# Expert stage's late back transposes, its second weights' high parts, and the last layer's transposes: other places in the queues

## The chip, the cores and the metric

One core of one Trainium2 chip runs the kernel. The metric is the device time of one execution in microseconds (us). Three timed runs of the kernel before are given by their median; the trace is that of one more execution, with the profiler on, and its own time is shown beside its span.

## What is computed

A stream `x` of 512 tokens by 512 features passes three blocks, each with a residual sum and a layer norm in front: a cross-attention over 8192 context rows, eight layers of linear attention with a feed-forward part, and a mixture of 64 small experts.

```python
x = x + xattn(ctx_1024, layernorm(x), ...)          # 8 heads of 64
x = x + attn_stack(layernorm(x), ...)               # 8 layers, feed-forward width 2048
x = x + ffn(layernorm(x), controller, f1, f2, bias) # experts

def ffn(x, controller, f1, f2, bias):
    grouped = x.reshape(..., -1, 16, 512)           # groups of 16 tokens
    logits = einsum('btd,des->btes', grouped, controller) + tie
    perm = (logits == max over the 16 tokens)       # one token a group for each expert
    sel = einsum('btd,btes->besd', grouped, perm)   # the chosen tokens
    inner = relu(einsum('besd,desf->besf', sel, f1) + bias)
    inter = einsum('besf,esfd->besd', inner, f2)
    return einsum('besd,btes->btd', inter, perm)    # back to the tokens
```

## The kernel before

All matrix products are made of 16-bit parts: an operand is split into a high part (ScalarE copies it to float16) and a low part (VectorE or GpSimd subtracts the high part, bfloat16), and `product3` (lines 67 to 69) sums three matmuls. Weights come as 12 chunks of 512 x 512 a layer through three stage buffers: SyncE's queue transfers a chunk (1024 KB) when the low part of the chunk that had the buffer is made, ScalarE makes its high part in four pieces, VectorE or GpSimd its low part. Each engine's instructions run in the order in which they are written, and semaphores tie the engines together. The order is written out by hand.

**Feed-forward end of a layer** (lines 1876 to 1885). For each of four token tiles t TensorE sums 16 groups f of three matmuls into one of two banks. Inside tile t, before group f = 10, it transposes tile t - 1's normalised result (`transposes`, line 1788) for what comes next. In the last layer (`last`) that next thing is the expert stage, and the input of these transposes is the outer layer norm of the final stream, so VectorE's work on tile t - 1 there is: bias (line 1431), the sum behind ScalarE's GELU (1436), norm (1416 to 1458), the sum into the stream (1640), and the second norm (`final_norm`, up to line 1483), with GpSimd's inverse roots (1369) between. Behind this VectorE has, in its order for tile t: four low parts of weights (1406), the transposed tile's low part (`low`, 1412), the row's low part (`row_low`, 1488), and then tile t's bias. ScalarE copies the transposed tile (1656) and the row (1661) for these.

**Expert stage** (`expert_phase`). Tokens are picked and gathered with a selection tensor `spread`. Then:

- Inner products (lines 2218 to 2231): 32 pairs of experts in four blocks b of eight, 12 matmuls a pair with 64 columns. The block's bias and relu are VectorE's (2084, 2088); ScalarE's copy (2145, shown as `xt_hi`) and VectorE's difference (2092) make the parts `in_hi` and `in_lo`.
- Back transposes n = 0 to 7 (`back_transposes`, line 2197): `spread` transposed, eight 128 x 128 transposes into one bank, which ScalarE empties (`back_copy`, line 2124). n = 0 to 3 go to `back_early` (the buffer `res`); n = 4 to 7, the late ones, go to `back_late`, which lies in `sel_hi` and so has to wait for all 32 inner products. Two banks serve all eight in turn; n = 0 to 3 stand in the middle of the blocks, n = 4 to 7 behind the last.
- Second weights: eight chunks m through two stage buffers. SyncE transfers chunk m + 2 when GpSimd has made chunk m's low part (line 2009); ScalarE's high parts (`weight_high`, line 2110) stand at fixed places of its order: 2 and 3 behind blocks 2 and 3, 4 to 7 behind quads 0, 2, 4 and 6. Chunks 4 to 7 go where the first weights lay.
- 16 quads q (lines 2267 to 2271): `expert_out(q)` makes `inter`; ScalarE's copy (2154, shown as `f_hi`) and VectorE's difference (2096, `f_lo`) make its parts; `give_back(q)` (line 2261) sums them to the tokens with the transposed selection as weights. TensorE's order is out(0), out(1), give(0), out(2), give(1) and so on. Quad q needs chunk q // 2.

ScalarE's order in this stage, before:

```python
for b in range(BLOCKS_OF_PAIRS):
    back_copy(b)
    act.wait_ge(inner_relu, b + 1)
    a.activation(in_hi[:, 8 * b:8 * b + 8, :], inner[b % 2], ACT.Copy).then_inc(in_hi_done, 1)
    if b >= 2:
        weight_high(b)
```

Of the kernel before, what the change touches and what calls it, by code (L numbers as in the profile page):

```python
# [8 lines left out]
F16 = mybir.dt.float16  # L9
# [6 lines left out]
TOK = 512  # L16
# [14 lines left out]
F2, KQVO, F1 = 0, 4, 8  # L31
# [1177 lines left out]
def layers_phase(k):  # L1209
    nc = k.nc  # L1210
    with ExitStack() as ctx:
# [9 lines left out]
        wt_hi, wt_lo = k.wt_hi, k.wt_lo  # L1221
# [99 lines left out]
        with nc.Block() as block:  # L1321
# [458 lines left out]
            def _(pe):  # L1780
# [10 lines left out]
                for t in range(TT):  # L1791
                    rows = slice(t * P, (t + 1) * P)
                    c = PAIRS - 1
# [9 lines left out]
                def body(l):  # L1803
                    last = is_last(l)
# [60 lines left out]
                    for j in range(4, 32):  # L1865
                        half, f = j // FT, j % FT
# [9 lines left out]
                    for t in range(TT):  # L1876
                        rows = slice(t * P, (t + 1) * P)
                        pe.wait_ge(tok_biased, 2 * TT * l + TT + t + 1)
                        pe.wait_ge(h_lo_done, 8 * l + (4 if t < 2 else 8))
                        for f in range(FT):  # L1880
                            if f == 10 and t:
                                transposes(m0 + TT + t - 1, t - 1, stream_event(t - 1) if last else None)
                            x = product3(t_, tok[t % 2][:], (h_hi[:, f, rows], h_lo[:, f, rows]),
                                         (wt_hi[:, F2 + f // 4, f % 4, :], wt_lo[:, F2 + f // 4, f % 4, :]),
                                         f == 0, f == FT - 1)
                        x.then_inc(tok_ready, 1)
# [11 lines left out]
EP = EX // 2  # L1898
QUADS = EX * GROUPS // P
# [4 lines left out]
def expert_phase(k):  # L1904
# [3 lines left out]
    BLOCKS_OF_PAIRS = EP // 8  # L1908
    with ExitStack() as ctx:
# [9 lines left out]
        wt_hi, wt_lo, f = k.wt_hi, k.wt_lo, k.res  # L1919
# [17 lines left out]
        sel_hi = sb("sel_hi", [P, CH, EP, TT, 2, TILE_GROUPS], F16)  # L1937
        sel_lo = sb("sel_lo", [P, CH, EP, TT, 2, TILE_GROUPS], BF16)
        back_early = f[:].rearrange("p t d -> p (t d)").bitcast(F16).rearrange("p (q t) -> p q t", t=TOK)
        back_late = sel_hi[:, 0:2].rearrange("p c e t s g -> p (c e t s g)").rearrange("p (q t) -> p q t", t=TOK)  # L1940
        inner = [k.stage[:, 2, n].rearrange("p (a n) -> p a n", a=8) for n in range(2)]

        in_hi = ft_hi[:].rearrange("p c n -> p (c n)").rearrange("p (a n) -> p a n", a=EP)
# [3 lines left out]
        work = [pb(f"e_work{n}", [P, D], F32) for n in range(4)]  # L1947
        outs = [pb(f"e_out{n}", [P, D], F32) for n in range(TT)]
        logit_bank, pick_bank, bias_bank, tp_bank = outs

        def back(q):
            return back_early[:, q, :] if q < QUADS // 2 else back_late[:, q - QUADS // 2, :]
# [29 lines left out]
        with nc.Block() as block:  # L1982
# [118 lines left out]
            @block.scalar  # L2101
            def _(act):
                a = nc.scalar

                def weight_high(m):
                    act.wait_ge(staged[m % 2], 16 * (m // 2 + 1))
                    if m >= 4:
                        act.wait_ge(inner_ready, 4 * (m - 3))
                    for n in range(4):
                        a.activation(wt_hi[:, slot(m), n, :], stage[m % 2][:, n, :], ACT.Copy).then_inc(w_hi, 1)  # L2110

                def pick_copy(part):
                    act.wait_ge(pick_ready, part + 1)
                    tiles = slice(0, LATE) if part == 0 else slice(LATE, TT)
                    a.activation(pick[:, tiles, :], pick_bank[:].bitcast(F16)[:, tiles.start * EX:tiles.stop * EX]
                                 .rearrange("p (t e) -> p t e", e=EX), ACT.Copy).then_inc(picks_done, 1)

                def back_copy(n):
                    act.wait_ge(back_ready, n + 1)
                    if n == QUADS // 4:  # L2120
                        act.wait_ge(inner_ready, EP)
                    dst = back_early if n < QUADS // 4 else back_late
                    at = 2 * n % (QUADS // 2)
                    a.activation(dst[:, at:at + 2, :], work[n % 2][:].bitcast(F16).rearrange("p (q t) -> p q t", q=2),
                                 ACT.Copy).then_inc(back_done, 1)

                act.wait_ge(k.c_in, 48)
                a.activation(ctl_hi[:], ctl[:], ACT.Copy).then_inc(ctl_hi_done, 1)
                weight_high(0)
                act.wait_ge(tp_ready, 1)  # L2130
                a.activation(ft_hi[:, :, tokens(1)], tp_bank[:].rearrange("p (c n) -> p c n", c=CH), ACT.Copy)\
                    .then_inc(ft_hi_done, 1)
                a.activation(f_hi[:, LATE, :], f[:, LATE, :], ACT.Copy).then_inc(fr_hi_done, 1)
                pick_copy(0)
                for n in range(TT * CH):
                    t, c = n // CH, n % CH
                    act.wait_ge(sel_ready, n + 1)
                    a.activation(sel_hi[:, c, :, t, :, :], packed(work[n % 4]), ACT.Copy).then_inc(sel_hi_done, 1)
                    if n == CH - 1:
                        pick_copy(1)  # L2140
                weight_high(1)
                for b in range(BLOCKS_OF_PAIRS):
                    back_copy(b)
                    act.wait_ge(inner_relu, b + 1)
                    a.activation(in_hi[:, 8 * b:8 * b + 8, :], inner[b % 2], ACT.Copy).then_inc(in_hi_done, 1)
                    if b >= 2:
                        weight_high(b)
                for n in range(QUADS // 4, QUADS // 2):
                    back_copy(n)
                for q in range(QUADS):  # L2150
                    act.wait_ge(inter_ready, q + 1)
                    if q >= 2:
                        act.wait_ge(given, q - 1)
                    a.activation(it_hi[q % 2], work[q % 2][:], ACT.Copy).then_inc(it_hi_done, 1)
                    if q % 2 == 0 and q < 8:
                        weight_high(4 + q // 2)

            @block.tensor
            def _(pe):
# [28 lines left out]
                def back_transposes(n):  # L2188
                    if n == 0:
                        pe.wait_ge(cleared, 2 * TT)  # L2190
                    if n >= 2:
                        pe.wait_ge(back_done, n - 1)
                    out = work[n % 2][:].bitcast(F16)
                    for h in range(2):
                        for t in range(TT):
                            q = 2 * n + h
                            x = t_.transpose(out[:, h * TOK + t * P:h * TOK + (t + 1) * P],  # L2197
                                             spread[:, t, q].rearrange("p a h b n -> p (a h b n)"), k.ident16[:])
                    x.then_inc(back_ready, 1)
# [18 lines left out]
                for b in range(BLOCKS_OF_PAIRS):  # L2218
                    if b >= 2:
                        pe.wait_ge(inner_biased, b - 1)  # L2220
                    for q in range(8 * b, 8 * b + 8):
                        if q % 8 == 4:
                            back_transposes(b)
                        out = work[2 + b % 2][:, (q % 8) * 2 * GROUPS:(q % 8 + 1) * 2 * GROUPS]
                        cols_ = slice((q % 4) * P, (q % 4 + 1) * P)
                        for c in range(CH):
                            x = product3(t_, out, (wt_hi[:, KQVO + q // 4, c, cols_], wt_lo[:, KQVO + q // 4, c, cols_]),
                                         (sel_hi[:, c, q].rearrange("p t s g -> p (t s g)"),
                                          sel_lo[:, c, q].rearrange("p t s g -> p (t s g)")),
                                         c == 0, c == CH - 1)  # L2230
                        x.then_inc(inner_ready, 1)
                for n in range(QUADS // 4, QUADS // 2):
                    back_transposes(n)

                def expert_out(q):

                    if q % 4 == 0:
# [14 lines left out]

                def give_back(q):

                    pe.wait_ge(it_lo_done, q + 1)
                    for part, it in enumerate((it_hi[q % 2], it_lo[q % 2])):
                        for turn in range(2):
                            for a in range(2):
                                t = 2 * a + turn
                                rows = slice(64 * a, 64 * a + 64)  # L2260
                                x = t_.matmul(outs[t][:], back(q)[rows, t * P:(t + 1) * P], it[rows, :],  # L2261
                                              start=q == 0 and part == 0,
                                              stop=q == QUADS - 1 and part == 1)
                    x.then_inc(out_ready if q == QUADS - 1 else given, 1)

                pe.wait_ge(back_done, QUADS // 2)
                for q in range(QUADS + 1):
                    if q < QUADS:
                        expert_out(q)
# [136 lines left out]
```

## Time and profile before

| | before |
|---|---|
| median of 3 timed runs | 2247.3 us (2246.72 to 2250.22) |
| the profiled execution's own time | 2242.1 us |
| its span | 2240.3 us |
| TensorE matmul busy | 2137.8 us (95%) |
| VectorE busy | 1634.0 us (73%) |
| ScalarE busy | 1099.4 us (49%) |
| GpSimd busy | 1007.1 us (45%) |
| transfers | 252.75 MB, mean 113 GB/s |

Times of rows count from the start of the span. A busy share is an average over stages of which each has its own limit. The page's 40 slices are 56 us long; the last layer's feed-forward part and the expert stage fill a little over the last two. A row of the order of time gives start and duration, engine, source line, operation, output and inputs, and in brackets the time that the engine idled ahead of it with what ended that. Successive matmuls overlap, so a matmul of 0.38 us can start every 0.216. Names follow the buffers: `f_hi`, `f_lo`, `xt_hi`, `sel_hi`, `res` and `stage` are used again by the expert stage for other things.

### The profile page before, as it was taken

How to read it: one execution, taken by the hardware profiler on the slowest of the kernel's cores; microseconds unless marked ns; L12 is line 12 of the kernel's file. 1: busy time of each engine (PE TensorE's matmuls, PEld its weight loads, DVE VectorE, ACT ScalarE, POOL GpSimd, SP SyncE). 2: the span in 40 equal slices, each digit the busy share in tenths (PEclk: the TensorE clock that was granted, in tenths of full speed). 3: DMA queues.
4: the chain of work that ended last, by engine and by line, in shares of the span. 5: the costliest groups of instructions: out<-in, count | busy, mean ns of one | idle time of the engine just before them, and what ended most of it. 6: DMA issues, size and time to landing. Idle time of an engine off the chain costs nothing. (4 is left out here: it accounts for less than half of the span.)

```text
span 2240.3 us, 37675 instructions
## 1 busy us (share of the span) xinstructions
PE 2137.8 (95%) x12744; PEld 1082.2 (48%) x12843; DVE 1634.0 (73%) x2360; ACT 1099.4 (49%) x1722; POOL 1007.1 (45%) x706
## 2 busy tenths in 40 slices
PE   5899999999999999999899999999999999999976
PEld 2444444433333333323475665757566575756633
DVE  6687777669989999999675756667575766757563
ACT  4123333334444444555464746656464665646545
POOL 0245555459999999878221302122130222213044
PEclk9999999999999999999899999999999999999988
DMA  3354554433223223332323332332333333233313
GB/s 118 129 171 162 175 193 161 149 117 94 85 85 96 87 85 92 117 101 75 125 81 120 94 131 86 132 123 77 118 99 124 93 132 123 76 115 103 117 40 112
DMA packets 159854, 252.75 MB, mean 113 GB/s; under 512 B 11506, under 2 KB 63986, under 8 KB 159730
## 3 DMA queue, kind: packets, MB, share of 16 engines
q1 hardware_dynamic: 159730, 250.96, 34.8%
q8 instruction: 94, 1.54, 0.3%
q14 instruction: 30, 0.25, 0.0%
HBM read 211.73 MB, written 36.70 MB: 111 GB/s over the span
## 5 line engine op out<-in xcount | busy, mean ns | idle before, releaser
L1369 POOL TENSOR_TENSOR l_rstd<-l_var_eps,neg_half 128x1 f32<-128x1 f32 x71 | 66.6, 938 | 832.7 <-DVE l_var_eps L1423 832.7
L67 PE MATMUL scores<-xt_hi,wt_hi 128*128 128x256 f16 (+3 forms) x1568 | 413.4, 275 | 9.7 <-DVE xt_lo L1412 4.3
L69 PE MATMUL scores<-xt_hi,wt_lo 128*128 128x256 f16 (+3 forms) x1568 | 413.1, 275 | 0.4
L68 PE MATMUL scores<-xt_lo,wt_hi 128*128 128x256 bf16 (+3 forms) x1560 | 410.6, 275 | 0.0
L901 DVE TENSOR_REDUCE pmax<-mx 128x1024 f32 (+1 forms) x196 | 240.1, 1225 | 35.4 <-PE mx L1079 21.8
L69 PE MATMUL l_tok<-wt_hi,h_lo 128*128 128x512 f16 x576 | 218.8, 380 | 1.7
L1652 ACT ACTIVATE wt_hi<-stage 128x512 f16<-128x512 f32 x384 | 213.6, 615 | 8.3 <-DMA stage<-in_L_attn_Wf 8.2
L1092 PE MATMUL scores<-q_hi,res 128*128 128x512 f16 x544 | 209.6, 385 | 6.0 <-ACT f_hi L1010 3.3
L1093 PE MATMUL scores<-q_lo,res 65*128 65x512 f16 x544 | 208.6, 383 | 0.0
L67 PE MATMUL l_tok<-wt_hi,h_hi 128*128 128x512 f16 x512 | 194.8, 380 | 0.0
L68 PE MATMUL l_tok<-wt_lo,h_hi 128*128 128x512 bf16 x480 | 182.6, 380 | 0.0
L67 PEld LDWEIGHTS scores<-xt_hi,wt_hi 128*128 128x128 f16 x1568 | 153.7, 98 | 54.9 <-issue 16.6
L69 PEld LDWEIGHTS scores<-xt_hi,wt_lo 128*128 128x128 bf16 x1568 | 153.8, 98 | 37.9 <-issue 1.0
L68 PEld LDWEIGHTS scores<-xt_lo,wt_hi 128*128 128x128 f16 x1568 | 153.7, 98 | 37.5 <-issue 0.8
L1380 POOL TENSOR_TENSOR wt_lo<-stage,wt_hi 128x512 bf16<-128x512 f32 x128 | 162.8, 1304 | 14.6 <-DVE res L1458 8.0
L1406 DVE TENSOR_TENSOR wt_lo<-stage,wt_hi 128x512 bf16<-128x512 f32 x256 | 161.4, 685 | 0.0
L1665 ACT ACTIVATE pre<-pre 128x512 f32<-128x512 f32 x64 | 40.3, 629 | 187.4 <-DVE pre L1431 187.4
L1010 ACT ACTIVATE xt_hi<-scores 128x1024 f32<-128x1024 f32 x68 | 69.6, 1023 | 119.1 <-PE scores L1093 118.8
L564 DVE SCALAR_TENSOR_TENSOR h_lo<-c_pj,kv_bias_cols,tab 128x512 f32<-128x512 f32 x128 | 90.2, 747 | 47.4 <-PE c_pj L69 47.4
L1010 ACT ACTIVATE f_hi<-scores 128x1024 f32<-128x1024 f32 x68 | 69.5, 1023 | 100.9 <-PE scores L1093 97.8
L634 ACT ACTIVATE wt_lo<-c_pj 128x512 f32<-128x512 f32 x64 | 38.2, 597 | 159.8 <-PE c_pj L69 159.8
L1092 PEld LDWEIGHTS scores<-q_hi,res 128*128 128x128 f16 x544 | 53.3, 98 | 110.5 <-issue 33.4
(323 smaller groups left out, 4844.1 us busy)
## 6 DMA issues: line engine op xcount, KB each, us to landing
stage<-in_L_attn_Wf SPq DMA_DIRECT2D x60, 1024.0 KB, 5.2
keys<-wt_hi SPq DMA_DIRECT2D x136, 128.0 KB
res<-keys SPq DMA_DIRECT2D x68, 256.0 KB, 3.3
vb<-values SPq DMA_DIRECT2D x68, 256.0 KB, 5.7
stage<-in_ctx SPq DMA_DIRECT2D x16, 1024.0 KB, 10.2
values<-wt_lo SPq DMA_DIRECT2D x16, 1024.0 KB
stage<-in_L_ffn_f SPq DMA_DIRECT2D x16, 1024.0 KB, 5.3
res<-keys SPq DMA_DIRECT2D x68, 128.0 KB, 5.3
```

Source lines behind the costliest of these rows:

```text
L67: pe.matmul(out, lh, rh, start=first, stop=False, **kw)
L68: pe.matmul(out, lh, rl, start=False, stop=False, **kw)
L69: return pe.matmul(out, ll, rh, start=False, stop=last, **kw)
L564: v.scalar_tensor_tensor(out=out, in0=pj[tile][:], scalar=k.bias_cols[:, tile:tile + 1], in1=tab[u][:, trig, :], op0=ALU.add, op1=ALU.mult ...
L901: v.tensor_reduce(maxima[:, :, bass.ds(j * MAX_COLS + max_column(q, x), 1)], mx[:], AX_X, ALU.max)\
L1010: a.activation(probs[j][:], sc[j % 2][:], ACT.Exp).then_inc(exp_done, 1)
L1092: t_.matmul(out, ka[slot][:, s, cols], k.q_hi[:, 2 * p + s, :], start=True, stop=False)
L1093: m = t_.matmul(out, kh[slot][0:HD + 1, s, cols], k.q_lo[:, 2 * p + s, :], start=False, stop=True)
L1369: g.tensor_tensor(rstd[:, t:t + 1], var_eps[:, t:t + 1], k.neg_half[:, 0:1], ALU.pow).then_inc(rstd_done, 1)
L1380: g.tensor_tensor(wt_lo[:, c, n, :], stage[stage_of(c)][:, n, :], wt_hi[:, c, n, :], ALU.subtract).then_inc(w_lo_pool, 1)
L1406: v.tensor_tensor(wt_lo[:, slot, n, :], stage[st][:, n, :], wt_hi[:, slot, n, :], ALU.subtract).then_inc(w_lo_dve, 1)
L1652: a.activation(wt_hi[:, slot, n, :], stage[st][:, n, :], ACT.Copy).then_inc(w_hi, 1)
```

## The change

In the last layer alone the transposes stand before group 13 instead of 10. In the expert stage, late transposes go to four banks of their own (those of the picks, the logits, the bias and the transposed tile, which the sums of the quads use later), n = 2, 3, 4 in block 2 and n = 5, 6, 7 in block 3; `back_late` lies in two weight slots whose inner products are the 24th and earlier; two late copies stand ahead of block 3's copy; the high parts of chunks 2, 3 and 4 stand behind blocks 1, 2 and 3, those of 5, 6 and 7 behind quads 0, 2 and 4; and TensorE waits for the selections quad by quad instead of for all of them.

```diff
@@ layers_phase, tensor
-                            if f == 10 and t:
+                            if f == (13 if last else 10) and t:
                                 transposes(m0 + TT + t - 1, t - 1, stream_event(t - 1) if last else None)
@@ expert_phase
-        back_late = sel_hi[:, 0:2].rearrange("p c e t s g -> p (c e t s g)").rearrange("p (q t) -> p q t", t=TOK)
+        back_late = wt_hi[:, KQVO + 4:KQVO + 6].rearrange("p a c n -> p (a c) n")
+        back_bank = [work[n % 2] for n in range(QUADS // 4)] + outs
@@ scalar
                 def back_copy(n):
                     act.wait_ge(back_ready, n + 1)
                     if n == QUADS // 4:
-                        act.wait_ge(inner_ready, EP)
+                        act.wait_ge(inner_ready, EP - 8)
-                    a.activation(..., work[n % 2][:].bitcast(F16)..., ACT.Copy)
+                    a.activation(..., back_bank[n][:].bitcast(F16)..., ACT.Copy)
...
                 for b in range(BLOCKS_OF_PAIRS):
                     back_copy(b)
+                    if b == BLOCKS_OF_PAIRS - 1:
+                        back_copy(b + 1)
+                        back_copy(b + 2)
                     act.wait_ge(inner_relu, b + 1)
                     a.activation(in_hi[:, 8 * b:8 * b + 8, :], inner[b % 2], ACT.Copy).then_inc(in_hi_done, 1)
-                    if b >= 2:
-                        weight_high(b)
-                for n in range(QUADS // 4, QUADS // 2):
+                    if b >= 1:
+                        weight_high(b + 1)
+                for n in range(QUADS // 4 + 2, QUADS // 2):
                     back_copy(n)
                 for q in range(QUADS):
...
-                    if q % 2 == 0 and q < 8:
-                        weight_high(4 + q // 2)
+                    if q % 2 == 0 and q < 6:
+                        weight_high(5 + q // 2)
@@ tensor
                 def back_transposes(n):
...
-                    if n >= 2:
+                    if 2 <= n < QUADS // 4:
                         pe.wait_ge(back_done, n - 1)
-                    out = work[n % 2][:].bitcast(F16)
+                    if n == QUADS // 4:
+                        pe.wait_ge(picks_done, 2)
+                        pe.wait_ge(ft_lo_done, 1)
+                        pe.wait_ge(bias_done, 1)
+                        pe.wait_ge(logits_done, 2)
+                    out = back_bank[n][:].bitcast(F16)
...
                         if q % 8 == 4:
-                            back_transposes(b)
+                            for n in ((0,), (1,), (2, 3, 4), (5, 6, 7))[b]:
+                                back_transposes(n)
...
-                for n in range(QUADS // 4, QUADS // 2):
-                    back_transposes(n)
...
                 def give_back(q):
+                    pe.wait_ge(back_done, q // 2 + 1)
                     pe.wait_ge(it_lo_done, q + 1)
...
-                pe.wait_ge(back_done, QUADS // 2)
+                pe.wait_ge(back_done, QUADS // 4)
```

## Rows read from the trace of the kernel before

**Rows 1.** Stretches, three tiles: start:end, length, engines' busy us (count), PEclk, DMA share, GB/s

```profile
2107.10:2120.20 13.10, 10.98 (x53) 5.07 (x52) 9.70 (x18) 3.82 (x7) 1.54 (x2) 1.00 0.20 57
2120.20:2135.00 14.80, 12.69 (x52) 5.51 (x52) 9.70 (x19) 3.83 (x7) 1.53 (x2) 0.88 0.34 114
2135.00:2148.10 13.10, 10.92 (x51) 4.89 (x50) 9.72 (x19) 3.82 (x7) 1.54 (x2) 1.00 0.05 18
```

**Rows 2.** Order of time, TensorE, last layer: tile 1, and one matmul of tile 2

```profile
2106.95 0.38 PE L67 MATMUL l_tok<-wt_hi,h_hi 128*128 128x512 f16 x1
...
2113.20 0.38 PE L69 MATMUL l_tok<-wt_hi,h_lo 128*128 128x512 f16 x1
2115.66 0.66 PE L1788 MATMUL l_tp<-ident,res 128*128 128x128 f32 x4 [2.07 <-DVE res L1483]
...
2129.28 0.63 PE L67 MATMUL l_tok<-wt_hi,h_hi 128*128 128x512 f16 x1
```

**Rows 3.** Order of time, VectorE, last layer, tiles 1 to 3

```profile
2107.15 0.69 DVE L1431 TENSOR_TENSOR pre<-l_tok,bc_ff 128x512 f32<-128x512 f32 x1 [3.93 <-PE l_tok L69]
...
2115.05 0.55 DVE L1483 TENSOR_SCALAR res<-x_sb,l_mv,l_rstd 128x512 f32<-128x512 f32 x1 [0.66 <-POOL l_rstd L1369]
...
2118.52 0.68 DVE L1488 TENSOR_TENSOR f_lo<-res,f_hi 128x512 bf16<-128x512 f32 x1
2120.23 0.69 DVE L1431 TENSOR_TENSOR pre<-l_tok,bc_ff 128x512 f32<-128x512 f32 x1 [1.03 <-PE l_tok L69]
...
2135.00 0.69 DVE L1431 TENSOR_TENSOR pre<-l_tok,bc_ff 128x512 f32<-128x512 f32 x1 [2.71 <-PE l_tok L69]
...
2148.08 0.69 DVE L1431 TENSOR_TENSOR pre<-l_tok,bc_ff 128x512 f32<-128x512 f32 x1 [1.03 <-PE l_tok L69]
```

**Rows 4.** The chain that ended last, expert stage: start, us, engine and line

```profile
2190.07 4.05 POOL wt_lo L2009 x4
...
2195.43 4.49 POOL wt_lo L2009 x4
...
2199.93 5.82 DMA stage<-in_L_ffn_f
...
2206.95 4.51 POOL wt_lo L2009 x4
...
2211.47 5.30 DMA stage<-in_L_ffn_f
```

**Rows 5.** Order of time, ScalarE, expert stage

```profile
2184.65 0.63 ACT L2145 ACTIVATE xt_hi<-stage 128x512 f16<-128x512 f32 x1 [1.36 <-DVE stage L2088]
...
2189.31 2.17 ACT L2110 ACTIVATE wt_hi<-stage 128x512 f16<-128x512 f32 x4
...
2212.36 2.19 ACT L2110 ACTIVATE wt_hi<-stage 128x512 f16<-128x512 f32 x4 [2.96 <-DMA stage<-in_L_ffn_f]
...
2216.80 2.19 ACT L2110 ACTIVATE wt_hi<-stage 128x512 f16<-128x512 f32 x4 [1.28 <-DMA stage<-in_L_ffn_f]
```

**Rows 6.** Order of time, TensorE, expert stage

```profile
2185.28 0.61 PE L2197 MATMUL e_work<-ident,spread 128*128 128x128 f16 x8
2185.72 0.19 PE L67 MATMUL e_work<-sel_hi,wt_hi 128*128 128x64 f16 x1
...
2196.59 1.95 PE L2197 MATMUL e_work<-ident,spread 128*128 128x128 f16 x16 [3.52 <-ACT sel_hi L2124]
...
2220.25 0.60 PE L2261 MATMUL e_out<-f_hi,res 64*128 64x512 f16 x4 [0.87 <-DVE f_lo L2096]
...
2232.50 0.60 PE L2261 MATMUL e_out<-f_hi,sel_hi 64*128 64x512 f16 x4
```

**Rows 7.** Line 2088: operation xcount, ns min/median/max, first and last start us

```profile
L2088 DVE SCALAR_TENSOR_TENSOR stage<-stage,cst x4: 692/936/1601, 2180.1 to 2191.7; 128x512 f32<-128x512 f32 x4
```

**Rows 8.** The page's transfer issues: output<-input, queue, count, KB each, median us to landing

```profile
stage<-in_ctx SPq DMA_DIRECT2D x16, 1024.0 KB, 10.2
```

More of the change, by code:

```diff
@@ L2120, in back_copy @@
                     if n == QUADS // 4:
-                        act.wait_ge(inner_ready, EP)
+                        act.wait_ge(inner_ready, EP - 8)
                     dst = back_early if n < QUADS // 4 else back_late
                     at = 2 * n % (QUADS // 2)
-                    a.activation(dst[:, at:at + 2, :], work[n % 2][:].bitcast(F16).rearrange("p (q t) -> p q t", q=2),
+                    a.activation(dst[:, at:at + 2, :], back_bank[n][:].bitcast(F16).rearrange("p (q t) -> p q t", q=2),
                                  ACT.Copy).then_inc(back_done, 1)
```

## The prediction

> **What bounds the kernel now.** The page comes first: TensorE is busy 95% of the span at clock 9 in nearly every slice, and only the last two slices fall to 7 and 6 tenths busy. Both edits lie there or just ahead, so I read the last 140 us alone. The table of stretches shows three tiles of the last layer at 13.1, 14.8 and 13.1 us, with TensorE busy 11 to 12.7 us in each and a granted clock of 0.88 in the middle one [rows 1]. TensorE's order of time says what is missing: in tile 1, 30 matmuls start between 2106.95 and 2113.20, 0.216 us apart, so the last of them leaves the array free at 2113.42; then nothing until the transposes at 2115.66, with 2.07 us counted idle [rows 2]. What they wait for is VectorE's normalised tile, 8.45 us after its bias addition began (2107.15 to 2115.60) [rows 3]. The same wait stands in tiles 2 and 3, three in all, and in tile 2 the matmuls behind it take 0.63 us instead of 0.38, the lower clock level of 1.2 GHz [rows 2].
>
> In the expert stage the chain of waits runs through neither TensorE nor VectorE, but through the second weight matrix: a chunk's low part on GpSimd (4.49 us), then the transfer for which that frees the stage (5.82), then high part, low part (4.51), transfer (5.30) and high part again [rows 4]. ScalarE takes the high parts in a fixed order and stands 2.96 us for chunk 6 and 1.28 for chunk 7, and every quad's own copy queues behind them [rows 5]. From the pickup at 2220.25 on TensorE has no stall up to the last quad: the give-back of quad 7 starts there, that of quad 14 at 2232.50, so 1.75 us a quad [rows 6].
>
> **Part one, transposes three groups later (line 1881, last layer alone).** Three groups are nine matmuls of 0.216: 1.94 us. In tiles 1 to 3 they move from behind the wait to in front of it; nothing is added, and no other layer changes. In tile 1 TensorE now comes to the transposes at 2113.42 + 1.94 = 2115.36 instead of 2113.42, still 0.3 us before their input is there, so they start at 2115.66 as before, and only nine instead of eighteen matmuls follow the four transposes (0.66 us). By TensorE alone tile 1 would end 1.94 us sooner. But VectorE is next: behind the normalised tile it has four weight low parts, then the transposed tile's low part, then the row's, which starts at 2118.52 and takes 0.68, and only then the next bias addition [rows 3]. That one idled 1.03 us for TensorE before, and can now start at about 2119.2 instead of 2120.23. So a tile's period becomes VectorE's own, 2107.15 to 2119.2 = 12.05 us, where it was 13.08, and TensorE keeps about 1.1 us of its wait in tiles 2 and 3, because it now starts its tiles ahead of VectorE. In tile 2 the period was 14.77 (2120.23 to 2135.00): the extra 1.7 is the stretch at half clock (0.88 granted over 14.8 us lacks 1.8 us) [rows 1]. With waits of 0.1 to 1.1 instead of 2.1 us I expect the clock to stay up. Before: 2107.15 to 2148.08, 40.93 us; after: 3 x 12.05 = 36.15. **4.8 us** saved; 3.1 if a half-clock stretch comes anyway. From there to the expert stage all hangs on VectorE's chain, so all of it arrives at the end. The cover of the later transposes is the 9 matmuls behind them (1.94 us) against VectorE's 3.6 us from 2115.6 to 2119.2: TensorE would end its tile last only if they took double.
>
> **Part two, expert stage.** *What moves on TensorE:* late transposes 4 to 7 came after the inner products, each waiting for ScalarE to empty one of two banks (the last pair, at 2196.59, idled 3.52 us [rows 6]). They now go to four other banks among the inner products of blocks 2 and 3, eight transposes each, 0.44 us by the spacing at 2185.28 to 2185.72 [rows 6]. That delays the end of block 2 by 0.9 us and that of block 3 by 1.8; block 3's products are not wanted until quad 12, and block 2's delay only moves VectorE's bias for it from 2187.32 to 2188.2. The new waits of transposes 4 (picks, logits, bias, low part) were fulfilled 15 us earlier and cost nothing. *What moves on ScalarE:* chunk 2's high part goes from 2189.31 to right behind the block 1 copy that starts at 2184.65 and takes 0.63 [rows 5], thus to 2185.2, and its stage is loaded by then: 4.1 us sooner. Behind it queue early copy 2 (1 us), which nobody waits for yet, and the block 2 copy. GpSimd follows: low part of chunk 2 from 2185.8, at the 5.36 us that it took before (2190.07 to 2195.43) [rows 4] until 2191.2; chunk 3's high part starts at 2190.3 behind the block 2 copy, so its low part runs without a gap, 2191.2 to 2195.7. Transfer of chunk 5, 5.82: 2201.5. Meanwhile chunk 4 has landed near 2196.6, and ScalarE, which by then has made early copy 3, late copies 4 and 5 and the block 3 copy, takes its high part to 2198.8, late copies 6 and 7 (1 us each) to 2200.7, quad 0's copy to 2201.3 and chunk 5 at 2201.5. Low part of chunk 5: 2202.2 to 2206.7; transfer of chunk 7, 5.30: 2212.0. Its high part is done at 2214.2, where it was done at 2218.99: the weight chain is **4.8 us sooner**.
>
> But the change also takes chunk 5, 6 and 7 at quads 0, 2 and 4, where they stood at 2, 4 and 6. ScalarE takes its instructions in order, so chunk 7's wait now stands before quad 5 and not before quad 7. Quad 5's copy (0.6) and its low part (0.7) put its give-back at 2215.5, with 9 more to quad 14 instead of 7: 2215.5 + 9 x 1.75 = 2231.25 against 2232.50. Of 4.8 us two quads (3.5) are given back: **1.3 us** remain. Bounds: with the low part of chunk 2 at 4.5 us and no other delay, 2.2; from the other side, if VectorE and GpSimd hold each other up, below zero, as a rival below works out. I take 1.3, nearest to the row of 5.36. TensorE has nothing to give to quads 2 to 5 at that time; at half clock behind the idle before quad 0 it still is ahead of ScalarE, since chunk 6 keeps ScalarE until about 2209.
>
> The trace shows VectorE's two-input operation (line 2088) at 0.692 us alone and at 1.601 at most, where GpSimd makes low parts [rows 7]. The Trainium skill, SBUF — State Buffer, section "SBUF: two separate sides", says that such an operation and a GpSimd operation hold a shared port pair exclusively, the later one blocked for the whole instruction. This speaks against the change, which puts GpSimd's low parts beside the block 2 operations that ran alone; the row agrees with it.
>
> **Sum.** 4.8 + 1.3 = 6.1 us from the profiled execution's own 2242.1: 2236.0. The timed runs' median is 5.2 above that execution, and I carry the difference over: **2241.2 us**.
>
> **Rivals.** (a) *Expert stage gives nothing.* If VectorE's two operations of block 2 are each held up by 0.91 (1.601 less 0.692), chunk 3's high part starts 1.8 us later, its low part 1.5 later, and so everything behind: 1.3 - 1.5 is -0.2. Also if the waits before quads 0, 2 and 4 cost as much as the chain gains. Sum 4.6, 2242.7. For: rows 7. Against: the median of the four operations there is 0.936, a third of that delay, though two of them ran beside low parts. (b) *The clock gives nothing back*: another half-clock stretch, or none in the timed runs of before, so that part one is 3.1: sum 4.4, 2242.9. For: only one of three equal waits was followed by a lower clock, so this is chance; against: each wait gets shorter. (c) *Slower: landings.* Chunks 4 to 7 are now asked of ScalarE before quads 0 to 5, so a late landing stalls everything. The context's transfers of the same size took 10.2 us to land in the median [rows 8], chunk 7's 5.30 [rows 4]. Two such transfers lie in a row (5, then 7): at 10.2 each the chain is 9.8 later, the expert stage 8.5 slower and the kernel 3.7 slower, 2251.0. It turns to slower from 8.4 us a landing (6.1 over two). Against: chunks 5 and 7 landed in 5.82 and 5.30 beside much the same work [rows 4]. (d) *The edit doesn't do what it says*: VectorE and not TensorE may already bound the tiles of the last layer, and part one gives 0. The 1.03 us that the bias addition idled for TensorE speak against it [rows 3]; with part two alone, 2246.0.
>
> **How the numbers follow.** Forecast 0.52 (2239.0 to 2242.8 by the bounds of part two and a microsecond of difference between runs), (a) 0.19, (b) 0.19, (c) 0.05, (d) 0.05. A measurement of this kernel can tell 0.2%, 4.5 us, from no change, so faster means below 2242.8: nearly all of the forecast, and some 0.45 of (a) and (b), which lie on that line: 0.62. Same: the rest of them and (d), 0.32. Slower: (c) and what I have not seen, 0.06. The range takes in the forecast with 2.2 in the expert stage and a second microsecond below, and (a) and (b) with as much above: 2237.5 to 2245.5.
>
> **What would show it.** Right: in the last layer the three transposes idle about 0.1, 1 and 1 us, VectorE's bias additions stand 12.05 apart with no idle time for TensorE before them, and the clock there is 1.00; in the expert stage the high parts start near 2185, 2190, 2197, 2202, 2207 and 2212 less 4.8, ScalarE waits for transfers at chunks 6 and 7, and the give-backs run without a gap from quad 5 on. Wrong: bias additions 13 apart; a gap in front of a later quad than 5; chunk 7's high part less than 3.5 us sooner against the start of the stage, which makes part two a loss.

## The result and the profile after

The changed kernel runs in 2239.89 us (median of 7 runs, 2237.49 to 2240.74), the kernel before beside it in 2246.93 (7 runs, 2243.55 to 2250.22). The ratio is 0.9975 (95% interval 0.9966 to 0.9984): 5.6 us faster, 3.6 to 7.6; 6.1 were forecast. (The medians lie 7.0 apart; where a gain is given with an interval, it is worked out from the ratio.) Run once more beside the experiments, it gave 2239.03 against 2244.17, ratio 0.9980 (0.9971 to 0.9989), 4.5 us (2.5 to 6.5). Rivals (a) with 4.6 and (b) with 4.4 lie in both intervals, so the times alone don't decide between them and the forecast; the profiles have to.

The two profiled executions differ by 1.8 us only (2242.1 and 2240.27), since the one of after reached the last layer's feed-forward part later: tile 0's bias addition began at 2110.59, in the one before at 2107.15 [rows 3], 3.4 us apart in code that is the same. The first feed-forward bias addition of all layers is already 3.2 apart (1193.6 against 1190.4), so this comes from the stages before the layers. From tile 0's bias addition to the end it is 2107.15 to 2240.3 = 133.2 us before and 2110.59 to 2238.5 = 127.9 after: 5.2 us.

Last layer, the stretches of tiles 1 to 3 (start:end, length, engines' busy us, granted clock, DMA share, GB/s), against rows 1:

```profile
2110.50:2122.50 12.00, 11.88 (x58) 5.45 (x56) 9.56 (x18) 3.83 (x7) 1.53 (x2) 1.00 0.17 54
2122.50:2134.50 12.00, 11.06 (x54) 5.09 (x52) 9.65 (x19) 3.82 (x7) 1.53 (x2) 1.00 0.29 89
2134.50:2146.50 12.00, 10.17 (x49) 4.50 (x46) 9.65 (x20) 3.82 (x7) 1.53 (x2) 1.00 0.25 87
```

The same tiles, TensorE's transposes in order of time, against rows 2:

```profile
2119.09 0.66 PE L1788 MATMUL l_tp<-ident,res 128*128 128x128 f32 x4
...
2131.05 0.66 PE L1788 MATMUL l_tp<-ident,res 128*128 128x128 f32 x4 [0.94 <-DVE res L1483]
...
2143.01 0.66 PE L1788 MATMUL l_tp<-ident,res 128*128 128x128 f32 x4 [0.94 <-DVE res L1483]
```

And VectorE, against rows 3:

```profile
2110.59 0.69 DVE L1431 TENSOR_TENSOR pre<-l_tok,bc_ff 128x512 f32<-128x512 f32 x1 [3.93 <-PE l_tok L69]
...
2121.96 0.68 DVE L1488 TENSOR_TENSOR f_lo<-res,f_hi 128x512 bf16<-128x512 f32 x1
2122.56 0.68 DVE L1431 TENSOR_TENSOR pre<-l_tok,bc_ff 128x512 f32<-128x512 f32 x1
...
2134.52 0.68 DVE L1431 TENSOR_TENSOR pre<-l_tok,bc_ff 128x512 f32<-128x512 f32 x1
...
2146.47 0.68 DVE L1431 TENSOR_TENSOR pre<-l_tok,bc_ff 128x512 f32<-128x512 f32 x1
```

The bias additions stand 11.97, 11.96 and 11.95 us apart and carry no idle time any more: the row's low part at 2121.96 runs straight into the next. TensorE waits 0, 0.94 and 0.94 us where it waited 2.06 or 2.07 three times, and the clock is 1.00 throughout. 40.93 us became 35.88.

Expert stage, the chain that ended last, against rows 4:

```profile
2184.83 4.06 POOL wt_lo L2010 x4
...
2190.21 5.40 POOL wt_lo L2010 x4
2195.63 5.24 DMA stage<-in_L_ffn_f
...
2201.66 4.50 POOL wt_lo L2010 x4
2206.18 5.10 DMA stage<-in_L_ffn_f
```

ScalarE in order of time, against rows 5 (the wt_hi lines are the high parts of chunks 2, 4, 5, 6, 7):

```profile
2183.53 0.63 ACT L2149 ACTIVATE xt_hi<-stage 128x512 f16<-128x512 f32 x1 [1.26 <-DVE stage L2089]
2184.07 2.18 ACT L2111 ACTIVATE wt_hi<-stage 128x512 f16<-128x512 f32 x4
...
2195.42 2.19 ACT L2111 ACTIVATE wt_hi<-stage 128x512 f16<-128x512 f32 x4 [1.77 <-DMA stage<-in_L_ffn_f]
...
2200.89 2.19 ACT L2111 ACTIVATE wt_hi<-stage 128x512 f16<-128x512 f32 x4 [0.97 <-DMA stage<-in_L_ffn_f]
...
2205.91 2.19 ACT L2111 ACTIVATE wt_hi<-stage 128x512 f16<-128x512 f32 x4 [1.14 <-DMA stage<-in_L_ffn_f]
...
2211.30 2.19 ACT L2111 ACTIVATE wt_hi<-stage 128x512 f16<-128x512 f32 x4 [2.22 <-DMA stage<-in_L_ffn_f]
```

TensorE's give-backs of quads 0, 5 and 14, against rows 6:

```profile
2200.78 1.04 PE L2269 MATMUL e_out<-f_hi,res 64*128 64x512 f16 x4 [7.92 <-DVE f_lo L2097]
...
2214.84 0.61 PE L2269 MATMUL e_out<-f_hi,res 64*128 64x512 f16 x4 [1.82 <-DVE f_lo L2097]
...
2230.60 0.60 PE L2269 MATMUL e_out<-f_hi,wt_hi 64*128 64x512 f16 x4
```

The stage is best measured from VectorE's first bias of the inner products (2179.39 before, 2178.84 after). Chunk 7's high part begins 37.41 us behind it before and 32.46 after, 4.95 sooner. The last gap is in front of quad 5 and no longer quad 7. The sum into the stream begins 55.72 us behind the first bias before (2235.11) and 54.46 after (2233.30): of the 4.95 only 1.26 arrives.

### The profile page after: what moved, and what is told of

It reads as the page before. It is cut to its first block and busy times, and to the rows that moved or that the text cites. A ratio compares the mean times of both kernels' runs of the same rounds, so it can differ in the third digit from the quotient of the medians.

```text
span 2238.5 us, 37792 instructions
## 1 busy us (share of the span) xinstructions
PE 2140.5 (96%) x12843; PEld 1082.2 (48%) x12843; DVE 1629.4 (73%) x2360; ACT 1098.9 (49%) x1722; POOL 1007.8 (45%) x706
## 5 line engine op out<-in xcount | busy, mean ns | idle before, releaser
L68 PE MATMUL l_tok<-wt_lo,h_hi 128*128 128x512 bf16 x512 | 194.0, 379 | 0.0
```

The lines of the kernel that those rows point to most:

```text
L68: pe.matmul(out, lh, rl, start=False, stop=False, **kw)
```

## Experiments

> The changed kernel once more, as the measure for the others of this call. If parts one and two add up as they measured alone (4.7 and 0): 4 to 6 us faster than before, and from VectorE's first bias of the inner products to its sum into the stream 54 to 55 us.

"Period" is the distance of the last layer's bias additions in the profile, "stretch" the time from the first bias of the inner products to the sum into the stream. Each ratio is to the kernel before that was run beside it; its medians were 2244.59 us (beside last layer alone, expert stage alone, quads 0, 3, 6 and low parts in gaps), 2244.17 (changed, low parts and quads, transposes alone, high parts alone) and 2244.92 (halves, copies first). Periods and stretches are from one profile each.

| kernel | median us | ratio (95% interval) | periods us | stretch us |
|---|---|---|---|---|
| before | | | 13.08, 14.77, 13.08 | 55.72 |
| changed | 2239.03 | 0.9980 (0.9971 to 0.9989) | 11.98, 11.97, 11.97 | 54.21 |
| last layer alone | 2240.20 | 0.9979 (0.9970 to 0.9988) | 11.98, 11.96, 11.97 | 55.74 |
| expert stage alone | 2245.11 | 1.0001 (0.9991 to 1.0011) | 14.77, 14.75, 13.08 | 54.05 |
| quads 0, 3, 6 | 2238.76 | 0.9969 (0.9958 to 0.9979) | 11.98, 11.96, 11.97 | 52.55 |
| low parts in gaps | 2238.65 | 0.9974 (0.9963 to 0.9985) | 11.53, 11.51, 11.52 | 56.25 |
| low parts and quads | 2236.65 | 0.9970 (0.9959 to 0.9980) | 11.15, 11.14, 11.14 | 54.04 |
| transposes alone | 2240.29 | 0.9984 (0.9975 to 0.9993) | 11.98, 11.96, 11.97 | 56.00 |
| high parts alone | 2243.97 | 0.9994 (0.9984 to 1.0004) | 11.98, 11.96, 11.97 | 59.02 |
| halves | 2229.63 | 0.9938 (0.9924 to 0.9951) | 11.15, 11.14, 11.14 | 48.08 |
| copies first | 2231.24 | 0.9941 (0.9927 to 0.9954) | 11.15, 11.14, 11.14 | 51.57 |

**Each part alone.** The last layer's edit on the kernel before (shown), and the expert stage's edits without it:

```diff
-                            if f == 10 and t:
+                            if f == (13 if last else 10) and t:
```

> Of the change only the last layer's transposes in front of group 13; the expert stage as before. Theory (TensorE's wait hides behind nine matmuls until VectorE's own queue is the bound): bias additions (line 1431) of tiles 1 to 3 stand 12.0 us apart, VectorE idles 0 for TensorE there; 3.1 to 4.8 us faster than before, 4.8 where the run of before has a half-clock stretch in these tiles. Rival, the edit does nothing because VectorE bounded the tiles already: 0 us, period 13.1. Rival, TensorE bounds and gains all of 1.94 us a tile: 5.8 us, period 11.1.

> Of the change only the expert stage; the last layer's transposes in front of group 10 as before. Theory (the weight chain runs 4.8 us sooner, but chunk 7's wait stands two quads earlier, 3.5 us): 1.3 us faster than before, from VectorE's first bias of the inner products to its sum into the stream 54.5 us against 55.7. Rival, nothing is left of it: 0 us. Rival, the whole gain of the weight chain arrives: 4.8 us.

The last layer's edit alone is 4.7 us faster (0.0021 of 2244.59; 2.7 to 6.7), with the periods of the theory; by these (11.97 us, not 13.1 or 11.1) both its rivals fall. The expert stage alone is not to be told from no change: 0.2 us slower, from 2.0 faster to 2.5 slower. Its profile does show the stretch 1.67 us shorter, as forecast, and those of the changed kernel 1.26 and 1.51. But two runs below have the same code in this stage, and theirs took 55.27 us (groups 12, 15 and 11) and 56.25 (low parts in gaps). In the first, chunk 7's high part began 33.28 us behind the first bias, in the others at 32.06 to 32.68. In the second, TensorE ran at the lower clock behind its wait in front of quad 5 (order of time, quads 5 and 6):

```profile
2213.54 0.71 PE L2276 MATMUL e_out<-f_hi,res 64*128 64x512 f16 x4 [2.12 <-DVE f_lo L2104]
2216.46 1.02 PE L2276 MATMUL e_out<-f_hi,res 64*128 64x512 f16 x4
```

The granted clock was 0.57 in the 4 us from 2213.32. The old stage had the same behind its quad 5 with the last layer alone (0.57 in the 4 us from 2211.12), so its 55.74 holds such a loss too, and the 55.72 of before does not. In five profiles the new stage's stretch is thus from 1.67 us shorter than before to 0.53 longer, and timed runs don't resolve it: that part two by itself gains is not shown.

Time is lost ahead of this stretch as well. In this profile and the two of the changed kernel the part from the stage's first statistics to the first bias took 26.0 to 26.1 us, in the profiles of before and of the last layer alone 25.0 and 25.3; but it took 25.2 with transposes alone and with quads 0, 3, 6, whose code up to there is the changed kernel's. From the first statistics to the sum into the stream it was 80.72 us before, 80.54 and 80.23 in the changed kernel's two profiles and 80.05 here, so that 0.2 to 0.7 us is left of the gain. What differs is the granted clock. Stretches of the selection, 9 to 17 us behind the stage's first statistics (columns as for the last layer above); in the expert stage alone:

```profile
2168.05:2176.05 8.00, 7.50 (x21) 2.44 (x21) 5.28 (x10) 4.92 (x10) 5.96 (x10) 0.60 0.00 0
```

The same stretch with the last layer alone:

```profile
2158.84:2166.84 8.00, 7.12 (x23) 2.15 (x23) 6.01 (x12) 5.60 (x11) 6.51 (x12) 0.79 0.00 0
```

The second run of the changed kernel has 0.60 there too, before, transposes alone and quads 0, 3, 6 have 0.79; the first profile of the changed kernel lost its time just behind, with 0.79 in the last 8 us ahead of the first bias, where before has 1.00. So where the lower clock falls differs between profiles of the same code, and some 0.8 us of such a gain goes with it or stays. That the clock is the whole of the 0.8 was not tried by itself.

**Where VectorE's bound begins.** Transposes in front of another group in each of the three tiles:

```diff
-                            if f == (13 if last else 10) and t:
+                            if f == ((0, 12, 15, 11)[t] if last else 10) and t:
```

> The changed kernel with the last layer's transposes in front of group 12 in tile 1, 15 in tile 2 and 11 in tile 3. Theory (VectorE's queue bounds from group 12 on; behind transposes in front of 11 TensorE has 15 matmuls, 3.24 us, and is 0.4 late): periods of 12.0, 12.0 and 12.4 us. Rival (each group of three matmuls counts 0.65): 12.6, 10.7 and 13.3.

A single execution (2242.76 us): the periods are 11.98, 11.96 and 14.12. Groups 12 and 15 change nothing, as the theory has it; each group counting 0.65 falls. Group 11 was 1.7 us worse than expected. The transposes' row of tile 3 (TensorE in order of time) shows a wait of 2.77 us:

```profile
2143.28 0.66 PE L1788 MATMUL l_tp<-ident,res 128*128 128x128 f32 x4 [2.77 <-DVE res L1483]
```

And the stretch behind it, with a mean granted clock of 0.71, partly at the lower level:

```profile
2143.20:2149.00 5.80, 5.58 (x19) 2.28 (x19) 3.73 (x8) 1.11 (x2) 0.00 (x0) 0.71 0.00 0
```

**VectorE's queue.** Of the four weight low parts of a tile, two go into waits of the tile ahead:

```diff
-                        tile_norm(l, TT + t, bc_ff)
+                        tile_scale(TT + t, bc_ff)
+                        if last and t < TT - 1:
+                            f1_low(l, t + 1, 0)
+                        tile_shift(l, TT + t, bc_ff)
...
+                    f1_low(LAYERS - 1, t + 1, 1)
                     dve.wait_ge(rstd_done, stream_event(t) + 1)
```

> The changed kernel, with two of the four weight low parts that VectorE makes in front of the transposed tile's low part taken ahead, in the last layer, into two waits of tile t - 1 for GpSimd's inverse root (0.51 and 0.67 us). Theory (VectorE's queue, 12.0 us a tile, bounds the last layer's tiles since the change; TensorE needs 10.9): period 10.9 to 11.1, 2.5 to 3.3 us faster than the changed kernel. Rival (the normalised tile's chain or TensorE bounds, and VectorE's queue only fills a wait): period 12.0, no faster.

The period falls to 11.52, half of what was expected; timed, the run is not to be told from the changed kernel (0.9974 against 0.9975 and 0.9980). VectorE's queue is the bound, but the second low part costs something elsewhere: GpSimd's inverse root, 0.55 us in the changed kernel (at 2117.91), takes 0.93 beside it. Tile 1 in order of time, VectorE:

```profile
2117.74 0.15 DVE L1423 TENSOR_SCALAR l_var_eps<-l_mv 128x1 f32<-128x1 f32 x1
2117.81 0.68 DVE L1406 TENSOR_TENSOR wt_lo<-stage,wt_hi 128x512 bf16<-128x512 f32 x1
2118.93 0.55 DVE L1487 TENSOR_SCALAR res<-x_sb,l_mv,l_rstd 128x512 f32<-128x512 f32 x1 [0.44 <-POOL l_rstd L1369]
```

And GpSimd:

```profile
2117.97 0.93 POOL L1369 TENSOR_TENSOR l_rstd<-l_var_eps,neg_half 128x1 f32<-128x1 f32 x1 [2.92 <-DVE l_var_eps L1423]
```

GpSimd starts while the low part runs and ends 0.4 us late, and VectorE then idles 0.44 for it. The Trainium skill, SBUF — State Buffer, section "SBUF: two separate sides", says that a VectorE instruction with two SBUF inputs and a GpSimd instruction that reads SBUF take turns on a shared pair of ports, the later one blocked until the earlier ends. The trace agrees in direction, though a full block until 2118.49 would have made 1.07 of the 0.93. That the low part beside it lengthens the inverse root is shown by the run of low parts and quads; that the port is the reason is not.

**Quads 0, 3 and 6.** Only the places of the last three high parts:

```diff
-                    if q % 2 == 0 and q < 6:
-                        weight_high(5 + q // 2)
+                    if q % 3 == 0 and q < 9:
+                        weight_high(5 + q // 3)
```

> The changed kernel, with the high parts of chunks 5, 6 and 7 behind quads 0, 3 and 6 instead of 0, 2 and 4. Theory (a transfer's wait costs what it costs because the quads behind it queue on ScalarE): chunk 7 is still done within a microsecond of the same moment, but 7 quads stand in front of it instead of 5, so 2 to 3 us faster than the changed kernel, some 9 faster than before; the gap in front of give-back 5 goes and one of under 1 us is left in front of 7. Rival (TensorE or the low parts bound the quads from 2 on, and the gap only moves): within 0.5 us of the changed kernel.

The stretch is 52.55 us, 1.9 less than the changed kernel's 54.46, though chunk 7's high part begins 1.6 us later (34.07 behind the first bias, 32.46 before). What a place costs can be read from the time between the start of chunk 7's high part and the sum into the stream: 18.48 us here and in low parts and quads, and 21.99 or 22.00 in the four profiles with quads 0, 2, 4 that have no lower clock behind quad 5. The difference, 3.5, is two quads of 1.75. So the places before quads 2 and 4 did cost most of what the weight chain gained. The size is the low end of what was expected. In timed runs, 0.9969 against 0.9975 and 0.9980 with overlapping intervals leaves it unproved.

**Low parts and quads.** The second low part now stands behind tile t's own bias addition, where GpSimd does nothing:

```diff
-                        for n in range(4):
+                        for n in range(1 if last and t else 0, 3 if last and t else 4):
                             f1_low(l, t, n)
...
                         tile_bias(l, TT + t, tok[t % 2][:], bc_ff)
+                        if last and t:
+                            f1_low(l, t, 3)
```

> The changed kernel with the high parts of chunks 5, 6, 7 behind quads 0, 3, 6, and in the last layer one of VectorE's four weight low parts in its first wait for the inverse root and one in the wait for ScalarE's GELU (0.7 us), where GpSimd does nothing. Theory (GpSimd's second inverse root was lengthened by VectorE's low part beside it, 0.55 to 0.93; with that gone the tile's own chain bounds): inverse roots 0.99 and 0.55 again, period 11.1 instead of 11.96, 2.6 us, and 2 us from the quads: 4 to 5 us faster than the changed kernel of this call. Rival (the period stays at 11.5 because of the tile's chain, not of GpSimd): 1.4 and 2, 3 to 3.5 us.

The inverse roots are 0.99 and 0.55 again and the period is 11.14: the theory holds, the rival falls. But by the medians the run is 2.4 us faster than the changed kernel and not 4 to 5, and the quads gave nothing (54.04). Chunk 6's and 7's high parts began 1.5 us later than with quads 0, 3, 6 alone (29.63 and 35.56 behind the first bias against 28.14 and 34.07), because quads 1 to 3 ran longer at the lower clock: in the stretch from 27 to 36 us behind the first bias the granted clock was 0.81, with quads 0, 3, 6 alone 1.00. I had not priced that TensorE comes back from its wait ahead of quad 0 at half clock.

**Half of part two each.** The changed kernel with all high parts at their old places; and with the new places, but the late transposes as before (the edit shown is the first's):

```diff
-                    if b >= 1:
-                        weight_high(b + 1)
+                    if b >= 2:
+                        weight_high(b)
...
-                    if q % 2 == 0 and q < 6:
-                        weight_high(5 + q // 2)
+                    if q % 2 == 0 and q < 8:
+                        weight_high(4 + q // 2)
```

> The changed kernel with all high parts of chunks 2 to 7 at their old places (behind blocks 2 and 3 and quads 0, 2, 4, 6): the late transposes alone are moved. Theory (the weight chain sets the end, the transposes are only what ScalarE's order needs): chunk 2's high part 9.9 us behind VectorE's first bias, as before; from that bias to the sum into the stream 55.7 to 56.5 us, 1 to 2 slower than the changed kernel. Rival (the late transposes and their banks were the delay): 54.5, the same as the changed kernel.

> The changed kernel with the late transposes as before (two banks, behind the inner products, all selections before quad 0), the high parts at their new places. Theory (late copies 4 and 5 now queue behind chunk 4's transfer, and the last two transposes behind those): quad 0's copy 23 to 24.5 us behind VectorE's first bias instead of 20.4, and the same stretch as above 56.5 to 57.5 us, 2 to 3 slower than the changed kernel. Rival (moving the high parts is enough): 54.5.

Transposes alone: stretch 56.00, no faster than before; they are not the delay. High parts alone: 59.02, 3.3 slower than before and more than expected; quad 0's copy stands 24.76 us behind the first bias, against 20.48 in the changed kernel, and from chunk 7's high part (35.63) to the sum it is 23.39 us and not 22.0, with a granted clock of 0.67 from 40 to 44 us behind the first bias. So neither half gains by itself: the earlier high parts need the late copies out of the way of chunk 4's transfer.

**Copies first.** The same finding carried on, over low parts and quads: all five remaining copies ahead of block 3's, so that quad 0 stands in front of chunk 4's transfer and not behind it, and the high parts of chunks 4 to 7 behind quads 0, 3, 6 and 9, whole, or in halves behind quads 0 and 1, 3 and 4, 6 and 7, 9 and 10 (shown):

```diff
                     if b == BLOCKS_OF_PAIRS - 1:
-                        back_copy(b + 1)
-                        back_copy(b + 2)
+                        for n in range(QUADS // 4, QUADS // 2):
+                            back_copy(n)
...
-                    if b >= 1:
+                    if 1 <= b < BLOCKS_OF_PAIRS - 1:
                         weight_high(b + 1)
...
-                    if q % 3 == 0 and q < 9:
-                        weight_high(5 + q // 3)
+                    if q % 3 < 2 and q < 12:
+                        weight_high(4 + q // 3, range(2 * (q % 3), 2 * (q % 3) + 2))
```

> The changed kernel with VectorE's low parts as in the run with low parts and quads, and on ScalarE all five remaining copies of transposed selections ahead of block 3's copy, so that quad 0's copy stands in front of chunk 4's transfer, and the high parts of chunks 4 to 7 in halves behind quads 0 and 1, 3 and 4, 6 and 7, 9 and 10. Theory (the quads are late only because their copies queue behind transfers on ScalarE; TensorE needs 1.75 us a quad): quad 0's copy 17 us behind VectorE's first bias instead of 20.5, no quad stands for a transfer, the sum into the stream 48.5 to 50.5 behind it instead of 54.2: 6 to 8 us faster than the changed kernel with the 2.5 of the last layer. Rival (low parts or transfers bound the quads): 53 to 54, 2.5 us.

> The same with whole chunks, 4 to 7 behind quads 0, 3, 6 and 9. Theory: a whole high part (2.2 us) holds up the quad behind it by 0.5 to 1 where TensorE has caught up, so 49.5 to 52 us behind VectorE's first bias, 0.5 to 2 slower than in halves. Rival: the same as in halves.

Halves: 2229.63 us, ratio 0.9938, 13.9 us faster than before (11.0 to 17.1), the last layer's low parts included, and well below the changed kernel; the stretch is 48.08, a little better than expected. TensorE, give-backs of quads 0, 1 and 14:

```profile
2195.48 1.04 PE L2275 MATMUL e_out<-f_hi,res 64*128 64x512 f16 x4 [4.09 <-DVE f_lo L2105]
...
2198.73 0.61 PE L2275 MATMUL e_out<-f_hi,res 64*128 64x512 f16 x4
...
2221.49 0.60 PE L2275 MATMUL e_out<-f_hi,wt_hi 64*128 64x512 f16 x4
```

From 2198.73 on, 13 quads take 22.76 us, 1.75 each with no gap: no quad stands for a transfer. The transfers are the same, so they bound the changed kernel's quads only through ScalarE's order. How much comes from the copies taken ahead and how much from the later places was not separated. In whole chunks the stretch is 51.57, 3.5 longer than in halves, in timed runs 1.6 us by the medians with overlapping intervals.

## Why the prediction was right, and where it wasn't

*Part one* came as worked out: the stretch from tile 0's bias to tile 3's is 5.05 us shorter (4.8), the period 11.96 (12.05), TensorE's waits 0, 0.94 and 0.94 (0.1, 1, 1), and VectorE's queue is late next. Alone it measures 4.7. That nothing is left of the half clock is shown by more than one profile: the 2.07 us wait was followed by a period of 14.8 in three of six cases (two profiles with the old place), the new place in none of 18 (the six profiles with all three tiles at group 13 and VectorE's order unchanged). Rival (b) stays out, rival (d) falls. The size holds some luck: 4.8 counts one half-clock stretch in the three tiles, as the one profile of before had it; the profile of the expert stage alone has two, and each is worth 1.7.

*Part two*: the weight chain is 4.95 us sooner (4.8), quad 5 carries the last gap, and the stretch is 1.26, 1.51 and 1.67 shorter in three profiles (1.3), but 0.45 shorter and 0.53 longer in two more with the same code. That two quads give back 3.5 is shown by quads 0, 3, 6. The steps on the way were less exact. "ScalarE waits for transfers at chunks 6 and 7" missed: it waits at 4 and 5 too, 1.77 and 0.97 us. The low part of chunk 3 was put at 4.5 and took 5.40, beside VectorE's block 3 work. Two other misses made up for it: chunk 2's low part began 0.4 us sooner behind the first bias than I had put it (5.99 against 6.4), and chunk 5's transfer took 5.24 and not 5.82. The moved transposes' price of 0.9 and 1.8 us did not show in this profile, where the biases of blocks 2 and 3 stand 7.38 and 11.52 us behind the first (before: 7.93 and 11.59), but did with quads 0, 3, 6 (8.86 and 13.27). That the weight chain came out within 0.15 us of its sum is therefore in part luck. Against the timed runs the 1.3 cannot be confirmed: alone, the part measured between 2.0 faster and 2.5 slower, and of the whole gain the timed runs show part one's 4.7.

*Rival (a)* expected VectorE's operations of block 2 to be held up by 0.91 each. Line 2089 (2088 before) shows otherwise, in block 2 and over all four:

```profile
2186.95 0.71 DVE L2089 SCALAR_TENSOR_TENSOR stage<-stage,cst 128x512 f32<-128x512 f32 x1
...
L2089 DVE SCALAR_TENSOR_TENSOR stage<-stage,cst x4: 692/763/1141, 2179.6 to 2191.1; 128x512 f32<-128x512 f32 x4
```

Its median is 0.763 where it was 0.936 [rows 7]: here GpSimd was the one that lost, 5.4 us a chunk instead of 4.5. In other runs VectorE lost too: block 2's operation took 1.14 with low parts and quads and 1.32 in halves. The rival's other ground, that the waits before quads 0, 2 and 4 cost as much as the chain gains, is not out: of 4.95 us they took 3.7, and the timed runs leave nothing that can be told from zero. *Rival (c)*: landings of 5.24 and 5.10 in the chain; it never came near 8.4. Its sum counts 5.30 for both transfers; with 5.82 and 5.30 the chain would be 9.3 and not 9.8 later, 2250.5 us in all.

*The clock* is the term that I left out. "At half clock behind the idle before quad 0 it still is ahead of ScalarE" held for the changed kernel, where chunk 6 and 7 kept ScalarE longer, but not in the run of low parts and quads; and behind the wait before quad 5, in low parts in gaps, the lower clock cost the stage more than part two was to gain (56.25 against 32.68 + 22.0 = 54.7 us). And the part ahead of the first bias, which I had counted on as unchanged, took 25.8 to 26.1 us in six profiles, with a lower clock there, and 25.0 to 25.3 in the other seven. The 5.2 us carried over from the profiled execution to the median is chance of the same kind: the kernel before ran from 2241.9 to 2250.2.

## What to carry to other kernels

Where an in-order engine makes both a transfer's follow-up and the copies that feed the next engine, ask which copies stand behind each wait: moving the wait earlier moves it ahead of more copies, and here gave back 3.5 of 4.95 us until those copies were taken ahead and the follow-ups split. Before moving work across a wait, name the engine that is late next; here it capped a 1.94 us move at 1.1, and groups 12, 13 and 15 were worth the same. An idle operation slot on one engine is only free if the engine that it waits for is not slowed by what fills it.

## What the runs showed of the hardware

In the last layer a wait of 2.06 or 2.07 us on TensorE was followed by the 1.2 GHz level in three of six cases, one of 2.77 us in the one case seen, waits of 0.94 or 0.95 us in none of twelve. The length of the wait does not tell alone: among the quads, waits of 1.89 (transposes alone), 2.12 (low parts in gaps) and 3.41 us (last layer alone) were followed by it, and waits of 1.82 (changed), 2.34 (groups 12, 15 and 11) and 3.01 us (before) were not. GpSimd's power operation on 128 x 1 elements goes from 0.55 to 0.93 us when a VectorE operation with two inputs in SBUF (0.68 us) is running beside it. With twice 24 transposes in a row among the inner products the clock stayed at 1.00 (the changed kernel's stretch of them):

```profile
2178.80:2192.00 13.20, 12.17 (x356) 11.81 (x356) 8.37 (x11) 9.47 (x15) 8.53 (x8) 1.00 0.42 136
```
